# One narrow-tiling visit per row of the first attention, a later join of maxima, and SBUF buffers at multiples of 128 bytes

### Which function is being tuned?

```python
def _L0_xattn_ref(hidden_states, encoder_hidden_states, wq, wk, wv, wo, ln_w):
    ...
    scores = jnp.einsum('bhqd,bhkd->bhqk', q, k) / np.sqrt(HEAD_DIM).astype(np.float32)
    attn = jax.nn.softmax(scores.astype(jnp.float32), axis=-1).astype(q.dtype)
    out = jnp.einsum('bhqk,bhkd->bhqd', attn, v)
    ...
x = x + _L0_xattn_ref(_layernorm(x, axis=-1), ctx_4096, L0_xattn_wq, L0_xattn_wk, L0_xattn_wv, L0_xattn_wo, L0_xattn_ln_w)
x = x + _L0_ffn_ref(_layernorm(x, axis=-1), L0_ffn_W_base, ...)
x = x + _L1_xattn_ref(_layernorm(x, axis=-1), ctx_4096, L1_xattn_Wq, L1_xattn_Wk, L1_xattn_Wv, L1_xattn_Wo)
x = x + _L1_ffn_ref(_layernorm(x, axis=-1), L1_ffn_A_w, L1_ffn_B_w, L1_ffn_Wq_w, L1_ffn_keys)
```

### What was edited?

`pv0` now takes a whole row at `j == R0 - 1`, and the sums of pairs are calls of their own at steps 13 and 5. Pairs are summed in all groups but for the last two rows of the last group, where the sums stay direct; VectorE adds the last pair. One more room for exponentials (`last0`) makes twelve. VectorE joins the maxima after item 1 of the group after next in place of item 0. The SBUF tensors are put in another order, three unused small ones are dropped and a filler of 16 bytes is added, so that the larger tiles behind them begin at other addresses.

```diff
-RX0, RE0 = 8, 11
+RX0, RM0, RE0 = 8, 11, 12
...
         ident = sb("ident", [P, P], F32)
-        lnw_sb = sb("lnw_sb", [P, DC], F32)
+        wrp = [sb(f"wrp{i}", [P, DC, RM], F32R) for i in range(2)]
+        row0 = sb("row0", [P, T], F32)
+        rb0 = sb("rb0", [P, T], F32)
+        ones0 = sb("ones0", [P, HD0], F32)
+        keys_sb = sb("keys_sb", [RM, E1], F32)
         wr0_raw = sb("wr0_raw", [P, DC, E0], F32)
         wr1_raw = sb("wr1_raw", [P, DC, RD1], F32)
...
+        lnw_sb = sb("lnw_sb", [P, DC], F32)
...
-        halfsum = sb("halfsum", [P, TT, 2], F32)
-        nmean = sb("nmean", [P, TT], F32)
-        sqsum = sb("sqsum", [P, TT], F32)
...
         t4 = sb("t4", [P, 4, TT], F32)
+        to_128 = sb("to_128", [P, 4], F32)
...
         def direct0(g, u):
-            return g == KV0 - 1 or (g == KV0 - 2 and u >= 2)
+            return g == KV0 - 1 and u >= 2
...
-            def pv0(g, u, i):
-                first, last = u == 0 and i == 0, u == UT - 1 and i == 1
+            def pv0(g, u):
+
+                first, last = u == 0, u == UT - 1
...
-                pe.wait_ge(exp0_done, chunk0(g, R0 - 1, u, i) + 4)
-                for j in range(R0):
-                    e = room0(g, j, u)[:, i * T:(i + 1) * T]
-                    mm = pe.matmul(ps[strip(j), OB0, :], v0[:, 2 * u + i, g * HD0:(g + 1) * HD0], e, start=first, stop=last, skip_group_check=True)
...
+                pe.wait_ge(exp0_done, chunk0(g, R0 - 1, u, 1) + 4)
+                for i in range(2):
                     for j in range(R0):
                         e = room0(g, j, u)[:, i * T:(i + 1) * T]
...
+                        mm = pe.matmul(ps[strip(j), OB0, :], v0[:, 2 * u + i, g * HD0:(g + 1) * HD0], e,
+                                       start=first and i == 0, stop=last and i == 1, skip_group_check=True)
...
+            PAIR_AT, LATE_AT = 13, 5
...
-                    if g == KV0 - 2 and i == 13:
+                    if j == R0 - 1 and (g > 0 or u > 0):
+                        pv0(*((g, u - 1) if u > 0 else (g - 1, UT - 1)))
+                    if g < KV0 - 1 and i == PAIR_AT:
                         pair_sums(g, 0)
-                    if j % 2 == 1 and (g > 0 or u > 0):
-                        pv0(*((g, u - 1) if u > 0 else (g - 1, UT - 1)), j // 2)
-                    if g < KV0 - 2 and i == 13:
+                    if g > 0 and i == LATE_AT:
+                        pair_sums(g - 1, 1)
+                    if g == KV0 - 1 and i == PAIR_AT:
                         pair_sums(g, 0)
-                    if 0 < g < KV0 - 1 and i == 5:
-                        pair_sums(g - 1, 1)
-            for i in range(2):
-                pv0(KV0 - 1, UT - 1, i)
+            pv0(KV0 - 1, UT - 1)
...
-            JOIN0 = 0
+            JOIN0 = 1
...
-                    if g > 0 and i == GT - 1:
+                    if 0 < g < KV0 - 1 and i == GT - 1:
                         invert0(g - 1)
+            v.wait_ge(pair_used, pair0(KV0 - 1, 0))
+            v.sem_inc(dve_steps, 1)
+            for j in range(R0):
+                v.wait_ge(exp0_done, chunk0(KV0 - 1, j, 1, 1) + 4)
+                v.tensor_tensor(esum[:, j, :], room0(KV0 - 1, j, 0), room0(KV0 - 1, j, 1), ALU.add).then_inc(pair_added, 1)
+            invert0(KV0 - 2)
```

More of the change, by code:

```diff
@@ L181, in block_program @@
         with ExitStack() as part:
-            more0 = sb("more0", [P, RE0 - RX0, 2 * T], F32, part)
+            more0 = sb("more0", [P, RM0 - RX0, 2 * T], F32, part)
         k1h_odd = sb("k1h_odd", [P, S1], F32R)
@@ L191, in block_program @@
         ident = sb("ident", [P, P], F32)
-        lnw_sb = sb("lnw_sb", [P, DC], F32)
+        wrp = [sb(f"wrp{i}", [P, DC, RM], F32R) for i in range(2)]
[3 more added lines that the diff above has]
+        keys_sb = sb("keys_sb", [RM, E1], F32)
         wr0_raw = sb("wr0_raw", [P, DC, E0], F32)
         wr1_raw = sb("wr1_raw", [P, DC, RD1], F32)
-        wrp = [sb(f"wrp{i}", [P, DC, RM], F32R) for i in range(2)]
-        keys_sb = sb("keys_sb", [RM, E1], F32)
+        lnw_sb = sb("lnw_sb", [P, DC], F32)
         neghalf = sb("neghalf", [P, TT], F32)
@@ L217, in block_program @@
         nmp = sb("nmp", [P, 2 * R0, TT], F32R)
-        row0 = sb("row0", [P, T], F32)
         sum0 = sb("sum0", [P, R0 * T // P], F32)
         inv0 = sb("inv0", [P, R0 * T // P], F32)
-        rb0 = sb("rb0", [P, T], F32)
-        ones0 = sb("ones0", [P, HD0], F32)
         t4 = sb("t4", [P, 4, TT], F32)
+        to_128 = sb("to_128", [P, 4], F32)
         with ExitStack() as part:
@@ L242, in block_program @@
                 esum = sb("esum", [P, R0, 2 * T], F32, inner)
+                last0 = sb("last0", [P, 2 * T], F32, inner)
         with ExitStack() as part:
@@ L258, in block_program @@
         with ExitStack() as part:
+            q16T = sb("q16T", [RM, P], F32, part)
+            zg = sb("zg", [P, N1], F32, part)
             sc1 = sb("sc1", [P, E1], F32, part)
@@ L265, in block_program @@
             t1 = sb("t1", [P, 3], F32, part)
-            q16T = sb("q16T", [RM, P], F32, part)
-            zg = sb("zg", [P, N1], F32, part)
         graw_x = x[:, 1, :]
@@ L431, in chunk0, with row_of @@
             return 2 * tile0(g, j, u) + i
-        def round0(g, u, i):
-            return g * C0 + 2 * u + i
+        def row_of(g, u):
+            return g * UT + u
         def room0(g, j, u):
@@ L440, in room0 @@
                 return ex[:, n, :]
-            return more0[:, n - RX0, :]
+            return more0[:, n - RX0, :] if n < RM0 else last0[:, :]
         def pair0(g, p):
@@ L689, in _ @@
                     load_g(G_WO0 + 3, rows(wo0, 3))
-            wait(pv0_done, round0(KV0 - 1, UT - 1, 1) + 1)
+            wait(pv0_done, row_of(KV0 - 1, UT - 1) + 1)
             load_ctx(1, 0)
@@ L972, in pv0 @@
                         pe.wait_ge(o0_free, g)
-                if first and direct0(g, u):
-                    pe.wait_ge(row0_out, g)
-                pe.wait_ge(exp0_done, chunk0(g, R0 - 1, u, i) + 4)
-                for j in range(R0):
-                    e = room0(g, j, u)[:, i * T:(i + 1) * T]
-                    mm = pe.matmul(ps[strip(j), OB0, :], v0[:, 2 * u + i, g * HD0:(g + 1) * HD0], e, start=first, stop=last, skip_group_check=True)
-                if direct0(g, u):
+                pe.wait_ge(exp0_done, chunk0(g, R0 - 1, u, 1) + 4)
+                for i in range(2):
                     for j in range(R0):
                         e = room0(g, j, u)[:, i * T:(i + 1) * T]
-                        mm = pe.matmul(ps[strip(j), RB0, :], ones0[:, :], e, start=first, stop=last, skip_group_check=True)
+                        mm = pe.matmul(ps[strip(j), OB0, :], v0[:, 2 * u + i, g * HD0:(g + 1) * HD0], e,
+                                       start=first and i == 0, stop=last and i == 1, skip_group_check=True)
+                if direct0(g, u):
+                    for i in range(2):
+                        for j in range(R0):
+                            e = room0(g, j, u)[:, i * T:(i + 1) * T]
+                            mm = pe.matmul(ps[strip(j), RB0, :], ones0[:, :], e, start=False, stop=last and i == 1, skip_group_check=True)
                 mm.then_inc(pv0_done, 1)
@@ L1369, in exp0 @@
                     row, head = divmod(user, R0)
-                    sc.wait_ge(pv0_done, round0(*divmod(row, UT), 1) + 1)
+                    sc.wait_ge(pv0_done, row + 1)
                     if not direct0(*divmod(row, UT)):
@@ L1379, in out0 @@
             def out0(g):
-                sc.wait_ge(pv0_done, round0(g, UT - 1, 1) + 1)
+                sc.wait_ge(pv0_done, row_of(g, UT - 1) + 1)
                 sc.copy(act[:, g, :], ps[:, OB0, :]).then_inc(o0_free, 1)
@@ L1401, in _ @@
                         g_split(G_WO0 + 1)
-                    if g > 0 and i == 3:
+                    if g > 0 and i == 4:
                         out0(g - 1)
-                    if g > 0 and i == (3 if direct0(g - 1, UT - 1) else 6):
+                    if g > 0 and i == 6:
                         sums0(g - 1)
@@ L1604, in _ @@
                     add_pair(g, 0)
-                if g < KV0 - 2:
+                if g < KV0 - 1:
                     add_pair(g, 1)
```

### Where does the old version spend its time?

The page is one execution under the profiler, slowest core; times in us unless marked ns, Lnnn a source line. Parts: engine busy times, 40 slices in busy tenths (PEclk is TensorE's granted clock), DMA queues, the critical chain, the costliest instruction groups (busy, mean ns, idle before and its releaser), DMA issues.

```text
span 910.6 us, 11842 instructions; the slowest of 8 cores (902.8 to 910.6 us)
## 1 busy us (share of the span) xinstructions
PE 870.1 (96%) x4414; PEld 646.2 (71%) x4414; DVE 457.0 (50%) x690; ACT 434.4 (48%) x684; POOL 444.8 (49%) x211
## 2 busy tenths in 40 slices
PE   6999999999999999999999999987899999998987
PEld 6988865555555337888788888865688888887865
DVE  2447787777767403752404231164455555655653
ACT  3252166565656573413311142355475675665741
POOL 4734357675767413426343233536154664652645
PEclk9999999999999999999999999999899999999998
DMA  8675222211220025523622147698438648656352
GB/s 218 180 205 130 71 54 54 67 37 32 66 66 14 15 60 152 162 81 104 209 92 68 48 143 241 195 250 235 128 104 252 176 119 232 182 122 157 93 150 70
DMA packets 83353, 114.61 MB, mean 126 GB/s; under 512 B 20528, under 2 KB 42288, under 8 KB 83280
## 3 DMA queue, kind: packets, MB, share of 16 engines
q1 hardware_dynamic: 83296, 113.86, 44.9%
HBM read 92.58 MB, written 14.96 MB: 118 GB/s over the span
## 4 chain that ended last, share of the span: by engine, by line
PE 84%; DMA 3%; DVE 3%; SPq 3%; POOL 2%; issue 2%; ACT 2%; POOLq 0%; ACTq 0%; DVEq 0%
PE ps L817 18%; PE ps L819 18%; PE ps L818 18%; PE ps L957 7%; PE ps L978 7%; PE ps L922 6%; PE ps L946 4%; PE ps L994 3%; SPq L618 2%; DMA x<-in_wq_dram 1%; PE ps L982 1%; DMA graw_more<-in_wq_dram 1%; PE ps L880 1%; POOL xl L1548 1%; DVE nmp L1750 1%
## 5 line engine op out<-in xcount | busy, mean ns | idle before, releaser
L1548 POOL TENSOR_TENSOR gl<-graw,gh 128x1024 fp32r<-128x1024 f32 (+1 forms) x81 | 168.2, 2077 | 294.1 <-ACT gh L1303 294.1
L1736 DVE TENSOR_REDUCE half<-ps 128x1 f32<-128x512 f32 x256 | 161.8, 683 | 58.7 <-PE ps L922 58.5
L1303 ACT ACTIVATE gh<-graw 128x1024 fp32r<-128x1024 f32 (+1 forms) x82 | 76.6, 934 | 202.7 <-PE ps L819 181.9
L1376 ACT ACTIVATE ex<-ps 128x512 f32<-128x512 f32 x190 | 100.3, 605 | 61.2 <-PE ps L957 60.8
L922 PE MATMUL ps<-kp,qp 96*128 96x512 f32 x256 | 106.2, 415 | 3.4 <-DVE half L1736 3.3
L957 PE MATMUL ps<-qp,kp 98*128 98x512 f32 x256 | 103.9, 425 | 0.9 <-ACT ex L1376 0.6
L1666 DVE TENSOR_TENSOR pl<-ps,ph 128x512 fp32r<-128x512 f32 x96 | 65.5, 686 | 72.1 <-ACT ph L1303 72.1
L1303 ACT ACTIVATE ph<-ps 128x512 fp32r<-128x512 f32 x96 | 57.3, 598 | 88.7 <-PE ps L946 88.7
L922 PEld LDWEIGHTS ps<-kp,qp 96*128 96x128 f32 x256 | 79.3, 310 | 17.2 <-DVE half L1736 9.0
L957 PEld LDWEIGHTS ps<-qp,kp 98*128 98x128 f32 x256 | 48.0, 191 | 54.4 <-ACT ex L1376 26.8
L1863 DVE TENSOR_REDUCE nmax<-ps 128x1 f32<-128x1536 f32 x32 | 56.2, 1757 | 51.9 <-PE ps L819 51.8
(11 more groups left out here) (248 smaller groups left out, 1971.6 us busy)
## 6 DMA issues: line engine op xcount, KB each, us to landing
graw<-in_wq_dram SPq DMA_DIRECT2D x24, 512.0 KB, 5.0
graw<-in_wo_dram SPq DMA_DIRECT2D x24, 512.0 KB, 4.7
craw<-in_ctxT_dram SPq DMA_DIRECT2D x15, 512.0 KB, 4.7
graw<-in_w_kv_dram SPq DMA_DIRECT2D x24, 256.0 KB, 2.8
qp<-qh SPq DMA_DIRECT2D x64, 64.0 KB, 2.0
graw<-in_wbase_dram SPq DMA_DIRECT2D x8, 512.0 KB, 3.4
graw<-in_w_kv_dram SPq DMA_DIRECT2D x8, 512.0 KB, 4.1
x<-in_wq_dram SPq DMA_DIRECT2D x8, 512.0 KB, 4.4
```

Source lines behind the costliest of these rows:

```text
L1303: return sc.activation(o, i, ACT.Copy, scale=scale)
L1376: sc.activation(room0(g, j, u)[:, i * T:(i + 1) * T], ps[:, st_bank(c), :], ACT.Exp).then_inc(exp0_done, 1)
L1548: return po.tensor_tensor(o, i, h.bitcast(F32), ALU.subtract)
L1736: v.tensor_reduce(half0[:, g % 2, j, t, half:half + 1], ps[:, item_bank(g, k), :], X, ALU.max).then_inc(mx0_done, 1)
```

### How long did it take before?

| what | value |
|---|---|
| time, median of 3 runs | 912.72 us |
| the profiled execution, its time | 912.38 us |
| its span on the slowest core | 910.6 us |
| TensorE busy | 870.1 us (96%) |
| VectorE, ScalarE, GpSimd busy | 457.0, 434.4, 444.8 us |
| chain that ended last, by engine | PE 84%, DMA 3%, DVE 3% |
| first attention, window | about 113 to 345 us, TensorE busy 227.4 of 232 us |
| granted TensorE clock, mean of that core | 0.991 |

### What did the forecast say?

The prediction took TensorE, busy 96% of the span, as the bound for the first attention and most of the rest. It summed 5.4 + 3.4 - 1.5 + 10 to a gain of 17 to 19 us, forecasting 894.5 us, range 886 to 906.

### Did it help?

New time over old: 0.9848, so faster.

The kernel after takes 0.9848 of the time before (95% interval 0.9819 to 0.9877), so 912.6 us become about 898.7. Its profiled execution took 897.49 us. The medians of all runs, 907.25 against 912.59 us, contain disturbed executions that the ratio leaves out.

What follows compares the result with a forecast made beforehand.

Steps and rivals of the forecast that it cites:

- Fewer visits: First attention, TensorE: 47 visits to the narrow tiling in place of 63, 16 x 0.34 us, saving 5.4 us.
- Fewer sums: First attention, TensorE: sums over pairs in place of direct ones save 32 of 304 narrow records, 3.4 us.
- The join: Seven joins on VectorE, 1.79 us each: joining one item later cancels against stalls in eight-item stretches, 1 to 2 us lost.
- The addresses: Aligned matmuls: 1,300 save 0.007 us each, 700 save 0.002, 512 score matmuls up to 5 us; 10 us after allowance.
- The other side: Steps differ through SBUF traffic or operand layout, and every eight-item stretch stalls 1 us or more, 14 in all: 914 to 918 us.

### Why was the prediction mostly right, and the step that missed?

**The outcome.** The kernel became 1.5% faster (0.9848, interval 0.9819 to 0.9877): of 912.6 us that leaves about 898.7, within the forecast range of 886 to 906 and some 4 us above the forecast 894.5. (The forecast's four terms add up to a gain of 17.3 us; its "17 to 19" has no term behind the upper end.) The main cause is TensorE's own time in the first attention, 229.3 to 220.8 us, by fewer entries into the narrow tiling and fewer narrow records; the smaller part is a shorter step of the full-width matmuls once their weights begin on multiples of 128 bytes, 676.6 to 670.9 us over the rest of the kernel, and 669.9 to 665.6 once the stretches at half the granted clock are taken off. The two are independent. With the addresses changed alone the kernel took 0.9941 of the time and the attention did not shrink (230.0 us, 229.1 without the stretches at half the clock, against 229.3); with the new order but the buffers 96 bytes past the grid the kernel took 0.9899 of the time, the attention 220.8 us and the rest 678.3.

**Fewer visits, forecast 5.4 us: right.** The forecast read 0.34 us for entering and leaving the narrow tiling and counted 16 visits fewer, 63 to 47. The traces give 62 and 46 visits, so the same difference, and the same 0.34 around a visit of twice the length. With the product with the values cut into half rows again, and all else as in the new kernel, 4.9 us came back in the attention. The difference is stalls: with the shorter stretches TensorE loses 9.7 us between visits, with the long ones 10.8. The Trainium skill ("TensorEngine Tiling (Array Packing)", Key Properties) says that changing the tiling mode drains TensorE, while changing the tile within a mode does not; the traces fit that, with a cost of 0.34 us a visit that does not grow with its length; they show the cost and not what TensorE does in it.

**Fewer sums, forecast 3.4 us: right, by the traces' account.** In the run with half rows 32 narrow records are gone and the number of visits is that of the kernel before. The time inside visits was 96.1 us before and 92.6 there, a wait in one visit left out: 3.4 us. No run changed the sums alone.

**The join, forecast to cancel against new stalls: right in size.** The forecast said that a later join of the row maxima saves about what stretches of eight score items lose to VectorE. TensorE lost 10.8 us in the steps between visits before and 10.8 after. Before, five of the joins held TensorE up by 1.4 us each, 7.1 in all. After, none does, and twelve stretches of eight items lose 0.48 us each, 5.8 in all; about 1.2 us more goes at the start and in the last group. With the join alone put back to its old place the attention took 222.8 us, so its place is worth 2.0 of the 7.1 in the new order. With the later join but half rows five joins still lost 0.8 us each, so it takes both, the later place and the long visit behind it, to hide a join. The forecast had allowed another 1 to 2 us of loss, which did not come.

**The addresses, forecast 10 us: the step that missed.** The size of one step was read rightly, 0.233 us falling to 0.227 for weights out of the shifted buffers. The count was not: some 1,300 full-width matmuls were given 7 ns each, and the score matmuls up to 5 us, half of it counted. In the traces only about 550, whose weights lie in `xh`, `xl`, `ch` or `cl` and whose moving data lie in a buffer that was aligned already, gained their 6 to 7 ns. Those of the second attention gained 0 to 6 ns, by group. Those with shifted moving data and aligned weights changed by -3 to +1 ns in the mean of a group's three products. The score matmuls gained nothing: the median step was 237 ns before and 238 after. And the 192 matmuls of the first stage with 256 columns became longer, 114 to 120 ns, which takes back about 1 us. Adding up the changes of all steps outside the attention gives some 4 us. The spans agree once the stretches at half the granted clock are taken off: 4.3 us for the new kernel, and 4.2 with the addresses alone changed, whose times give 5.4 (interval 3.0 to 7.8). So the term was worth 4 to 5.5 us in place of 10. The attention gave back a little of that, 8.5 us in place of 7.3, and the forecast's error of 4 us is the rest.

**The other side.** The strongest way to a slower kernel was that the steps differ through traffic or layout and that each long stretch stalls by 1 us. The run with the addresses alone rules out the first half: nothing but the addresses changed, and the steps fell by 6 to 7 ns. The lost time rules out the second: a long stretch stalls by 0.48 us, and the total is level at 10.8 us.

### What carries over to other kernels?

A change between the full and the narrow tiling has a fixed price, here 0.34 us, so narrow work is best saved up and done in one visit; the limit is how far the other engines fall behind in the longer stretches between, here VectorE at 0.61 us an item against 0.47, which cost 0.48 us for each stretch of eight items. A rare long task of such an engine, as the join of maxima, belongs just ahead of a long visit that needs nothing of it: here that took 1.4 us off each of five joins. And where each full-width matmul with 512 columns loads its own weights, look at where the weights begin in SBUF: 64 or 96 bytes past a multiple of 128 (32 was not tried) each of them cost 6 to 7 ns of 233, which no wait shows. And before a gain of a few us is read from the spans of single executions, look at the granted clock of each: here it made 3.0 of a difference of 7.2 us.

### What did the runs show of the hardware?

Steps of TensorE from start to start, medians over the eight cores of each trace, by where the large buffers begin:

```
moving, weights            on the grid   64 bytes past   96 bytes past
gh, ch  (512 columns)      227 ns        234 ns          234 ns
gl, xh  (512 columns)      227           233             234
ch, gh  (512 columns)      227           232             235
cl, gh  (512 columns)      227           226             233
ch, gl  (512 columns)      227           229             232
gh, ah  (never shifted)    227           227             227
gh, ch  (256 columns)      120           114             117
score matmuls               238           237             238
```

The columns are the kernel after, the kernel before and the kernel after without its filler. Two things were unexpected. Moving data 64 bytes past the grid cost 2 ns in the mean of the three products with `ch` and `cl`, and 96 bytes past it as much as weights do (6 to 7 ns). And matmuls with 256 columns were fastest off the grid. The timelines show the latter, in the kernel with the buffers 96 bytes past the grid and in the kernel after (nine steps, 1.08 us; the first has 0.35 us for three):

```profile
25.84 0.28 PE L817 MATMUL ps<-gh,cl 128*128 128x256 f32 x1
...
26.19 0.28 PE L817 MATMUL ps<-gh,cl 128*128 128x256 f32 x1
```

```profile
28.20 0.28 PE L818 MATMUL ps<-gh,cl 128*128 128x256 f32 x1
...
29.28 0.28 PE L818 MATMUL ps<-gh,cl 128*128 128x256 f32 x1
```

Why is open, and no run was made for it. Also open is why the score matmuls do not react. The half of them that is for the maxima loads weights out of `qp` with a stride of four elements, and such a load takes 310 ns where that of the others takes 191.

The join's last subtraction, 128 x 16 elements, took between 0.18 and 1.92 us in the kernel after and 0.18 to 2.81 before: the same instruction on the same shapes. The Trainium skill ("SBUF — State Buffer", Who interferes with whom) says that a VectorE instruction with two SBUF inputs contends with a GpSimd instruction that reads SBUF. The traces fit that, as GpSimd's additions of 2.39 us run through the groups and VectorE's reductions out of PSUM stay at 0.67 to 0.69 us; no run here took those additions away.
